# Moving the blank fill of the attention layer's own-term table from the pair layer to the sort's stretch

**Trace summary.** How to read it: one execution, slowest core, us unless ns; L and a number is a source line. 1 busy time by engine, 2 the same in 40 slices (tenths; PEclk the granted TensorE clock), 3 DMA queues, 4 the chain that set the end, 5 groups by cost and what they waited for, 6 DMA issues and landing times. The chain is left out here.

```text
span 6445.0 us, 56951 instructions
## 1 busy us (share of the span) xinstructions
PE 3469.2 (54%) x12150; PEld 1967.8 (31%) x12150; DVE 3716.2 (58%) x4303; ACT 1751.8 (27%) x3305; POOL 3538.9 (55%) x3662
## 2 busy tenths in 40 slices
PE   3565655573443344344444424677666766776772
PEld 2344433341222222222222212333333333333331
DVE  9988955552333333333333343777777777777776
ACT  1233323371111111111111111333333333333331
POOL 5430033326666666666666656666666666666653
PEclk8566667785666666666666655767777677667665
DMA  8756457713333334333333312333333333333331
GB/s 198 208 187 202 150 154 194 132 28 91 102 103 101 103 100 106 99 101 104 106 99 100 104 43 63 86 85 87 85 87 85 86 86 85 86 86 85 88 81 32
DMA packets 994791, 677.97 MB, mean 105 GB/s; under 512 B 645273, under 2 KB 798667, under 8 KB 993734
## 3 DMA queue, kind: packets, MB, share of 16 engines
q1 hardware_dynamic: 718424, 341.42, 21.1%
q0 software_dynamic: 116880, 124.33, 10.4%
q10 hardware_dynamic: 159390, 211.24, 9.7%
HBM read 344.06 MB, written 332.55 MB: 105 GB/s over the span
## 5 line engine op out<-in xcount | busy, mean ns | idle before, releaser
L1655 POOL DMA_INDIRECT got<-tabg,ix x1568 | 1481.5, 945 | 874.7 <-DMA t<-rows 427.9
L1461 POOL DMA_INDIRECT got<-tabg,ix x1568 | 1481.5, 945 | 788.2 <-issue 455.3
L182 PE MATMUL p_out<-ident,run 128*128 128x128 f32 (+1 forms) x3136 | 667.6, 360 | 410.4 <-ACT rows L1519 213.4
L1559 DVE TENSOR_TENSOR_SCAN own<-mk,own,p_first 128x512 f32<-128x512 bf16 x195 | 247.1, 1267 | 1100.0 <-remote 874.4
L182 PEld LDWEIGHTS p_out<-ident,run 128*128 128x128 f32 (+1 forms) x3136 | 547.3, 216 | 733.4 <-issue 599.5
L1481 PE MATMUL p_inter<-hid,W 128*128 128x512 f32 x392 | 313.5, 894 | 806.3 <-issue 676.9
L1790 DVE TENSOR_TENSOR_SCAN top<-p_reset,top,logit 128x512 f32<-128x512 f32 x195 | 249.6, 1280 | 537.3 <-ACT logit L1764 228.7
L168 PE MATMUL p_small<-ident,ea 128*32 128x128 f32 (+1 forms) x784 | 179.6, 376 | 690.7 <-ACT rows L1753 613.8
L1483 PE MATMUL p_gate<-hid,WF 128*128 128x512 f32 x392 | 293.3, 841 | 285.8 <-ACT gate L1513 148.1
L1528 ACT ACTIVATE hid<-pre,B 128x512 f32<-128x512 f32 x196 | 141.2, 720 | 1113.7 <-DVE pre L1575 797.2
L498 DVE TENSOR_TENSOR_SCAN run<-p_mk,run,feat 128x512 f32<-128x512 f32 x302 | 370.5, 1268 | 54.7 <-remote 32.8
(11 more groups left out here) (348 smaller groups left out, 6831.8 us busy)
## 6 DMA issues: line engine op xcount, KB each, us to landing
t<-rows ACTq DMA_DIRECT2D x195, 512.0 KB
first<-start SPq DMA_DIRECT2D x390, 256.0 KB
t<-rows ACTq DMA_DIRECT2D x195, 288.0 KB
got<-tabg,ix POOLq DMA_INDIRECT x3136
start<-zeros SPq DMA_DIRECT2D x100, 500.0 KB
ea<-in_ea_dram SPq DMA_DIRECT2D x390, 128.0 KB
mk<-marks SPq DMA_DIRECT2D x780, 64.0 KB
start<-zeros SPq DMA_DIRECT2D x195, 256.0 KB
```

Of the source, the lines that this page charges most:

```text
L182: mm = nc.tensor.transpose(bank[0:g.p, cc, :], by_place(t, g)[:, :, cc], ident[:, :])
L1461: nc.gpsimd.indirect_dma_start(got[s][0:g.p, cc, h, :], None, tabg, bass.IndirectOffsetOnAxis(ap=ix[0:g.p, g.n, h, cc:cc + 1], axis=0)).th ...
L1655: nc.gpsimd.indirect_dma_start(got[s][0:g.p, cc, h, :], None, tabg, bass.IndirectOffsetOnAxis(ap=ix[0:g.p, g.n, h, cc:cc + 1], axis=0)).th ...
```

**Old kernel.**

| what | value |
|---|---|
| time, median of 3 runs | 5560.88 us (5550.1 to 5565.84) |
| span of the profiled execution | 6445.0 us |
| VectorE busy in the span | 3716.2 us (58%) |
| GpSimd busy | 3538.9 us (55%) |
| TensorE matmul busy | 3469.2 us (54%) |
| ScalarE busy | 1751.8 us (27%) |
| DMA over the span | 677.97 MB, mean 105 GB/s |

**Task.**

```python
# L2_gnn: the pair layer
pair_emb = jnp.concatenate([node_emb[src], node_emb[dst]], axis=-1)
h = jax.nn.relu(pair_emb @ W1 + b1)
interaction = h @ W2 + b2
gated = interaction * jax.nn.sigmoid(interaction @ Wg + bg)
summed = jax.ops.segment_sum(gated, src, num_segments=N)
...
# L3_gnn: the attention layer
g = jax.nn.leaky_relu(xl[src] + xr[dst] + e, NEG_SLOPE)
logits = jnp.einsum('ehc,hc->eh', g, att)
```

**Modification.**

`start3` is filled by a second `Blank` object that borrows the zeros and the "cleared" semaphore of the first. SyncE's queue issues its 100 writes of 500 KB, one ahead of the loads of each of the groups 96 to 195. `edges_3` loses its 196 writes of zeros, its tile of zeros, that tile's memset and two semaphores.

```diff
             blank = Blank(nc, sb, sem, c, start2)
+            blank_next = Blank(nc, sb, sem, c, start3, blank)
...
                     if len(filled) < 100:
                         blank.fill(sp, len(filled), len(filled) + 1)
                         filled.append(n)
+                    if n >= NG + 1 - 100:
+                        blank_next.fill(sp, n - (NG + 1 - 100), n - (NG + 1 - 100) + 1)
                     load(Group(None, n))
                 blank.fill(sp, len(filled), 100)
                 sp.wait_ge(indexed, 16 * 4)
                 blank.wait(sp)
+                blank_next.wait(sp)
...
 class Blank:
-    def __init__(self, nc, sb, sem, c, table):
+    def __init__(self, nc, sb, sem, c, table, lent=None):
         self.width = E * D // P // 100
-        self.nc, self.zeros = nc, sb(c, "zeros", [P, self.width])
+        self.nc, self.zeros = nc, lent.zeros if lent else sb(c, "zeros", [P, self.width])
         self.flat = table.rearrange("r f -> (r f)").rearrange("(p n) -> p n", p=P)
-        self.cleared, self.filled = sem(c, "cleared"), sem(c, "filled")
+        self.cleared, self.filled = lent.cleared if lent else sem(c, "cleared"), sem(c, "filled")
...
-def edges_3(nc, sb, ps, sem, ix, marks, tabg, start, prime, next_start, t2, ident, b2a, w2b, b2b, w2g, b2g):
+def edges_3(nc, sb, ps, sem, ix, marks, tabg, start, prime, t2, ident, b2a, w2b, b2b, w2g, b2g):
...
-        zeros = sb(c, "zeros", [P, 2 * C * D])
-        blank, blanked = sem(c, "blank"), sem(c, "blanked")
...
                     sp.dma_start(first[s][0:g.p, :, :, :].rearrange("p c h f -> p (c h f)"), interleaved(start, pairs, 2 * g.w)).then_inc(first_in[s], 16)
-                    sp.dma_start(interleaved(next_start, pairs, 2 * g.w), zeros[0:g.p, :]).then_inc(blanked, 16)
-
-                sp.wait_ge(blank, 1)
+
                 each(sp, (0, load))
-                sp.wait_ge(blanked, 16 * (NG + 1))
...
-                nc.vector.memset(zeros[:, :], 0.0).then_inc(blank, 1)
```

More of the change, by code:

```diff
@@ L241, in build @@
             marks_1 = Marks(nc, sb, ps, sem, c, 1, srcs, marks, ident)
-            sort_and_edge_sums(nc, sb, ps, sem, si, di, flip, srcs_all, dsts_all, ends, ends_1, marks_1, blank, src, ix4,
+            sort_and_edge_sums(nc, sb, ps, sem, si, di, flip, srcs_all, dsts_all, ends, ends_1, marks_1, blank, blank_next, src, ix4,
                                ea64, marks, t1, wsum, wn, ident, sel2)
@@ L245, in build @@
                    (wn, w0a, b0a, w0b, b0b, u1, w1a, b1a, w1b, b1b, g1, be1))
-        edges_3(nc, sb, ps, sem, ix3, marks, tabg[0], start2, prime, start3, t2, ident, b2a, w2b, b2b, w2g, b2g)
+        edges_3(nc, sb, ps, sem, ix3, marks, tabg[0], start2, prime, t2, ident, b2a, w2b, b2b, w2g, b2g)
         node_chain(nc, sb, ps, sem, X, order[1], order[0], dst, nid, ident, prime, t2, (wl, wr), (bl, br), tabg[1], tabo[1], start3)
@@ L389, in scans_beside, with sort_and_edge_sums @@
     return out
-def sort_and_edge_sums(nc, sb, ps, sem, si, di, flip, srcs, dsts, ends, ends_1, marks_1, blank, src, ix4, ea64, marks, t1, wsum, wn, ident, sel2):
+def sort_and_edge_sums(nc, sb, ps, sem, si, di, flip, srcs, dsts, ends, ends_1, marks_1, blank, blank_next, src, ix4, ea64, marks, t1, wsum, wn, ident, sel2):
     steps = list(network())
```

**Estimate beforehand.** The prediction took GpSimd's gathers to set the pair layer's pace, with late transfers perhaps causing its DMA waits. From 5560.9 us, less 90 there, plus 30 behind the sort, it got 5501, rounded to 5500 us, range 5390 to 5610.

**Effect.** The kernel now needs 0.81% more time.

| kernel | time, median | ratio to before |
|---|---|---|
| before | 5555.93 us (4 runs, 5550.1 to 5565.84) | |
| after | 5602.76 us (4 runs, 5599.67 to 5604.37) | 1.0081, 95% interval 1.0069 to 1.0093 |

A forecast was written before the change was run, and what follows sets the result against it.

The forecast's parts named there:

- a gain of 90 us in the pair layer: Pair layer: removing the writes of zeros shortens GpSimd's DMA waits, some 340 us over the layer, by 90 us.
- The price of one write: Each 500 KB write of zeros takes about 1.2 us of all DMA engines, from stretches with and without fills.
- The loss behind the sort: Groups running alone after the sort: 76 writes, 91 us of transfers, mostly fit; loads queued behind them lose 30 us.
- The writes under the sort are free: Sort's stretch: the first 24 or so new writes cost nothing, as VectorE is busy and DMA share is 0.48.
- The other side: Rival: gathers hold the pair layer unmoved, the stretch behind the sort turns DMA-bound and pays 91 us, 5650 us; slower 0.27.

**Why the prediction was wrong.**

The kernel became slower, by 47 us (ratio 1.0081), and the prediction had 5500 us and a chance of 0.56 for faster.

**The main cause.** From the end of the sort to the last group of edge sums, the DMA engines were already busy 0.81 of the time; the new writes add 96 us of DMA work to a stretch of 320 us, the engines become full (0.97 over the stretch, up to 361 GB/s), the stores of the edge sums free their two buffers late (ScalarE waits 80.2 us for them instead of 23.0 us), the scans wait for ScalarE, and the stretch takes 366 us. With the writes added there and the pair layer left as it was, the kernel took 5604.8 us against 5602.76 us of the change and 5556.65 us of before: the whole loss is there. With the same writes moved under the sort it took 5559.5 us, and with writes of a tenth of the size, added to the kernel before, 5559.78 us.

**The step that failed: a gain of 90 us in the pair layer.** The prediction took 149.2 us in 1,000 us of GpSimd waits "ended by a DMA" as late transfers, spread them over the layer (340 us) and gave the removed writes a good quarter of them. There was nothing to gain. In a second profile of the unchanged kernel those waits are absent, and the layer's 1,568 gathers take 1958.3 us with the writes and 1958.2 us without. Their pace is 1958.3 / 1567 = 1.25 us from one start to the next, and GpSimd's own issuing sets it. The profile at hand had two signs of this: its span lay 884 us above the timed runs, and the attention layer, which has no such writes, had 427.9 us of waits on a DMA as well. The waits were priced all the same.

**The price of one write: right.** It was put at 1.2 us of all DMA engines, from two stretches with and without fills. Measured: 229 GB/s x 320 us and 315 GB/s x 366 us differ by 42 MB, or 82 writes of 512,000 bytes, for 96 us, which is 1.17 us each (the trace has 81 writes there). With the writes placed under the sort it was a little more: 79 GB/s and 0.21 of the share over 400 us are 62 writes and 84 us, 1.4 us each.

**The loss behind the sort: mis-sized, and by another wait.** The prediction had 91 us of transfers for 76 writes and let a third of them, 30 us, come through, as loads that queue behind the writes. The trace has 81 writes there; of 96 us of DMA work 47 us came through, about half. No engine waited for a load of edges or marks: the wait that grew is that for the stores, from 23.0 to 80.2 us, and a hundred writes of a tenth of the size in the same places of the queue cost 6 us. It had reckoned with a share of 0.70, from a window of the stretched profile; in an undisturbed one the stretch is at 0.81 and the 100 us from 900 us on are at 0.99 before any new write. With writes of half the size, added to the kernel before, the loss was 15 us (9 to 22), so half of the bytes are not free either; whether the loss grows faster than the bytes stays open.

**The writes under the sort are free: right.** The kernels are 0.6 us apart at 778 us, where VectorE leaves the sort, and all hundred writes placed at groups 9 to 108 cost 0.04% (-0.05% to 0.14%).

**The other side.** The forecast named the right mechanism for it, an unmoved pair layer and a DMA-bound stretch behind the sort, at 5650 us. With the same mechanism the time was 5602.76 us, as half of the transfers still found room. That the change would make the kernel slower had a chance of 0.27.

The Trainium skill, "DMA: Bandwidth & Descriptors", Specifications, puts the share of HBM bandwidth of one core at about 358 GB/s and the fabric's ceiling at 435 GB/s. The trace does not show the first as a ceiling for this one core: 100 us of the full stretch move 349 to 361 GB/s, and single slices of 8 us up to 393 GB/s. All of them stay below the second. No run here tells what it is that binds.

**What to carry to other kernels.**

Before a wait in a profile is priced, compare the span with the timed runs, and look for a like wait in a stretch that does not have the suspected cause; if it is there too, it is no evidence. A background transfer cost nothing here where another engine set the pace: under the sort (VectorE) and in the pair layer (GpSimd), where it had been all along. So find out first whether it costs anything where it is, and do not move it just to where the queue has a regular slot. Read the DMA share in parts of 100 us and not only as a mean, since one full part among free ones may be what takes its toll.

**What the runs showed of the hardware that was not expected.**

- One and the same program can leave a profile whose waits are not those of its timed runs: 6445.0 us and 5554.9 us of span, with 2355.0 and about 1958 us for the attention layer's 1,568 gathers. The duration of a single gather was 945 ns in both; only the time between them changed.
- Gathers issued back to back stand 1.25 us apart, while each is shown with 945 ns. The distance is the same with and without 256 KB more a group beside them (118 and 92 GB/s). The Trainium skill, "Perfetto Trace Analysis", DMA Instruction — SWDGE (GPSIMD), says that the end of such an instruction in a profile is when its last descriptor is written, not when the data have landed. The trace agrees: of one group of eight gathers in the second profile of before, the last begins at 2506.42 us and is shown as ended at 2507.36 us, and TensorE's wait for that group's rows is ended by the DMA at 2511.53 us, 4.2 us later (timeline view):

```profile
2506.42 0.94 POOL L1461 DMA_INDIRECT got<-tabg,ix  x1 [0.30 <-issue]
2511.53 1.11 PE L175 MATMUL p_got<-ident,got 128*128 128x128 f32 x4 [5.48 <-DMA got<-tabg,ix]
```

- Zeros written in rows of 4,000 bytes are cheap: 42 MB in 96 us of DMA work is some 440 GB/s while engines are busy (the shares are rounded, so give or take 15), against 229 / 0.81 = 283 GB/s for the mix of the stretch before, in which 88,223 of 112,106 packets are under 512 bytes. That the size of the packets makes the difference was not tried.
